# Full-height last-key products, exponentials split around the key copies, and two maxima moved up in a perceiver block

## The edit

The last key's value row and probability row get 128 partitions in place of one; GpSimd zeroes both once at the start, and the loads and copies still write only partition 0. The product for the last key then runs over all 128 rows. Eight of the sixteen decay exponentials are issued between and behind the key copies 1 to 3 (two, two and four of them), in all steps but the fourth of each group. The first two maxima go ahead of the second, third and fourth addition.

```diff
-        last_row = take(2, D, rows=1)
-        last_probT = take(2, D, rows=1)
+        last_row = take(2, D)
+        last_probT = take(2, D)
...
+            sp.wait_ge(pad_zero, 1)
             sp.wait_ge(q_evac, 2 * DB)
             load_diag(0, 0)
...
             pool.memset(q_diag[:, :, :, :, :], 0.0).then_inc(diag_zero, 1)
+            pool.memset(last_row, 0.0).then_inc(pad_zero, 1)
+            pool.memset(last_probT, 0.0).then_inc(pad_zero, 1)
...
                         if i == 1 and ahead:
                             context_var(b + 2, p)
+                        if i == 0 and attend:
+                            maxima(b, p, (0, 1))
...
-                if attend:
+                if attend and not before:
                     maxima(b, p, (0, 1))
...
-            def decay_exp(h, m):
+            def decay_exp(h, m, states):
                 act.wait_ge(dt_ready, h + 1)
                 at_least(act, state_ready, h * DB + m)
-                for n in range(NS):
+                for n in states:
...
-                    for m in range(1, DB):
+                for m in range(1, DB):
+                    if attend:
                         key_out(b, p, m)
+                    if now and r != 3:
+                        decay_exp(*now, range(m * 2 - 2, m * 2 + (2 if m == DB - 1 else 0)))
...
                 if now:
-                    decay_exp(*now)
+                    decay_exp(*now, range(0 if r == 3 else 8, NS))
...
             act.wait_ge(over_zeroed, 16)
+            act.wait_ge(pad_zero, 2)
             context_out(0, 0)
...
-                    ins = mm(Y0[:, cols], last_row[0:1, p, cols], last_probT[0:1, p, cols], start=False, stop=True)
+                    ins = mm(Y0[:, cols], last_row[:, p, cols], last_probT[:, p, cols], start=False, stop=True)
```

More of the change, by code:

```diff
@@ L241, in perceiver_block @@
         diag_zero = sem("diag_zero")
+        pad_zero = sem("pad_zero")
         par_loaded = sem("par_loaded")
```

## What the kernel has to compute

```python
def xattn(x, xf, ...):                       # xf: 32 x 257 x 384
    q = (layernorm(x) @ q_w + q_b).reshape(B, T, H, dh)      # H = 16, dh = 32
    k = (layernorm(xf) @ k_w + k_b).reshape(B, N, H, dh)     # N = 257
    v = (layernorm(xf) @ v_w + v_b).reshape(B, N, H, dh)
    att = jnp.einsum('bthd,bnhd->btnh', q, k) / np.sqrt(dh)
    w = jax.nn.softmax(att, axis=2)
    return jnp.einsum('btnh,bnhd->bthd', w, v).reshape(B, T, D)

def ssm_step(h, inp):                        # after delta = softplus(x @ Wd + bd)
    xt, dt, Bt, Ct = inp
    h = jnp.exp(dt[..., None] * A) * h + (dt * xt)[..., None] * Bt[:, None, :]
    return h, jnp.einsum('bdn,bn->bd', h, Ct) + xt * D_skip

x = x + xattn(layernorm(x), ctx)
x = x + ssm(layernorm(x))
x = x + ffn(layernorm(x))                    # top 2 of 8 experts, and a shared one
```

## Where the time went without the edit

| | before |
|---|---|
| median of 3 runs | 1458.68 us (1458.05 to 1463.01) |
| profiled execution: time, span | 1458.7 us, 1456.9 us |
| PE (TensorE matmul) busy | 1298.2 us, 89% of the span |
| PEld (TensorE weight load) busy | 974.6 us, 67% |
| DVE (VectorE) busy | 935.4 us, 64% |
| ACT (ScalarE) busy | 718.7 us, 49% |
| POOL (GpSimd) busy | 91.1 us, 6% |
| chain that ended last | PE 69%, DVE 17%, issue 6%, ACT 5% |

### Its profile

How to read it: one execution, slowest core, us unless ns; L and a number is a source line. 1 busy time by engine, 2 the same in 40 slices (tenths; PEclk the granted TensorE clock), 3 DMA queues, 4 the chain that set the end, 5 groups by cost and what they waited for, 6 DMA issues and landing times.

```text
span 1456.9 us, 19891 instructions
## 1 busy us (share of the span) xinstructions
PE 1298.2 (89%) x6502; PEld 974.6 (67%) x6503; DVE 935.4 (64%) x1403; ACT 718.7 (49%) x1726; POOL 91.1 (6%) x141
## 2 busy tenths in 40 slices
PE   3899999989999898999956779979999999999980
PEld 1477776767667676766734324368989889898880
DVE  7132348888887987888799951224546546566663
ACT  1244456667576666767654510114445434455550
POOL 4000000000000000000000003000000000000004
PEclk9999999999999999999967789999999999999995
DMA  5010020200202011020131006213636646467646
GB/s 214 13 41 26 15 84 26 82 16 24 84 15 83 24 44 54 13 83 16 59 119 58 1 5 219 65 45 121 201 109 212 213 130 191 130 203 221 207 135 191
DMA packets 153818, 138.14 MB, mean 95 GB/s; under 512 B 25139, under 2 KB 126821, under 8 KB 151589
## 3 DMA queue, kind: packets, MB, share of 16 engines
q1 hardware_dynamic: 150148, 125.22, 27.2%
q0 software_dynamic: 3616, 12.23, 2.4%
HBM read 122.54 MB, written 12.78 MB: 93 GB/s over the span
## 4 chain that ended last, share of the span: by engine, by line
PE 69%; DVE 17%; issue 6%; ACT 5%; DMA 1%; POOL 1%; DVEq 0%; POOLq 0%; SPq 0%; ACTq 0%
PE T L1520 10%; PE K L1520 10%; PE K L1349 9%; PE S L1528 8%; PE K L1341 8%; DVE work L782 3%; PE Y L1386 3%; PE S L1359 3%; DVE work L788 3%; DVE work L763 2%; PE Y L1387 2%; PE Y L1528 2%; PE K L1295 2%; DVE work L776 2%; ACT work L1141 2%
## 5 line engine op out<-in xcount | busy, mean ns | idle before, releaser
L999 DVE TENSOR_TENSOR w_part<-ffn,w_part 128x1536 fp32r<-128x1536 f32 x91 | 159.7, 1756 | 91.0 <-ACT w_part L1247 90.5
L1341 PE MATMUL K<-work 128*128 128x257 f32 x768 | 182.1, 395 | 0.0
L1349 PE MATMUL K<-work 128*128 128x512 f32 x384 | 170.0, 592 | 0.0
L1520 PE MATMUL T<-xgT,w_part 128*128 128x256 f32 (+1 forms) x1056 | 157.3, 299 | 10.3 <-issue 6.9
L1341 PEld LDWEIGHTS K<-work 128*128 128x128 f32 x768 | 148.7, 200 | 24.5 <-ACT work L1104 2.8
L1520 PEld LDWEIGHTS T<-xgT,w_part 128*128 128x128 f32 x1056 | 149.9, 191 | 20.8 <-issue 12.5
L1141 ACT ACTIVATE work<-work 128x124 f32<-128x124 f32 x512 | 151.0, 384 | 25.9 <-DVE work L782 19.3
L1520 PE MATMUL K<-xgT,w_part 128*128 128x256 f32 (+1 forms) x1056 | 155.4, 296 | 0.0
L782 DVE TENSOR_TENSOR_SCAN work<-work 128x2048 f32<-128x2048 f32 x32 | 141.5, 4421 | 14.7 <-ACT work L1141 14.1
L1247 ACT CAST w_part<-ffn 128x1536 fp32r<-128x1536 f32 x91 | 133.9, 1476 | 26.9 <-PE Y L1528 26.7
L1520 PEld LDWEIGHTS K<-xgT,w_part 128*128 128x128 f32 x1056 | 146.1, 190 | 0.0
(11 more groups left out here) (193 smaller groups left out, 1742.2 us busy)
## 6 DMA issues: line engine op xcount, KB each, us to landing
ffn<-in_L_ffn_Wg SPq DMA_DIRECT2D x91, 256.0 KB, 2.9
ffn<-in_L_ffn_Wu SPq DMA_DIRECT2D x91, 256.0 KB, 3.2
ffn<-in_L_ffn_Wd SPq DMA_DIRECT2D x91, 256.0 KB, 3.6
work<-bc_scratch SPq DMA_DIRECT2D x16, 1024.0 KB, 4.7
work<-in_ctx SPq DMA_DIRECT2D x32, 384.0 KB, 3.2
ffn<-slot_rows SPq DMA_DIRECT2D x9, 768.0 KB, 4.5
slot_outs<-y_out SPq DMA_DIRECT2D x8, 512.0 KB, 3.5
x_sb<-in_x SPq DMA_DIRECT2D x2, 1024.0 KB, 7.8
```

The costliest lines, as they stand in the source:

```text
L999: dve.tensor_tensor(w_part[:, c % WS, 1, :, :], w_raw[:, c % WS, :, :], w_part[:, c % WS, 0, :, :], ALU.subtract).then_inc(w_low, 1)
L1341: ins = mm(KV[m % 2][:, 0:N], k_w_sb[:, c, m * P:(m + 1) * P], ctxT[:, p, c, 0:N], start=(c == 0), stop=(c == CB - 1))
L1349: ins = mm(KV[n % 2][:, :], ctxT[:, p, c, n * P:(n + 1) * P], v_w_sb[:, c, :], start=(c == 0), stop=(c == CB - 1))
L1520: ins = mm(dst[c % 2][:, 0:width], w_part[:, c % WS, a, i, k * P:(k + 1) * P], xgT[:, b, k, 0:width], start=(k == 0 and a + b == 0), stop= ...
```

## A guess before measuring

TensorE, busy 93.64 of 100 us, was taken as nearly the limit of the 32 attention and state space steps. 1458.7 less 50 and 8 gave 1400.7; fills give back about 1: 1402 us, range 1384 to 1424.

## Timing with the edit

New time over old: 0.9739, so faster.

| | before | after |
|---|---|---|
| median | 1458.61 us (1458.05 to 1463.01) | 1421.38 us (1420.25 to 1422.86) |
| profiled execution: time, span | 1458.7 us, 1456.9 us | 1421.5 us, 1419.8 us |
| PE busy, share of the span | 1298.2 us, 89% | 1246.9 us, 88% |
| DVE busy | 935.4 us, 64% | 932.6 us, 66% |
| ACT busy | 718.7 us, 49% | 716.4 us, 50% |

The ratio is 0.9739, with a 95% interval of 0.9718 to 0.976: 37.2 us less. All of it lies in the steps of attention: the last output copy begins at 711.60 us in place of 748.61, 37.0 us earlier.

What follows compares the result with a forecast made beforehand.

Steps and rivals of the forecast that it cites:

- The price of the breaks: TensorE's output products: 0.39 us a block lost at changes between 128-row and one-row operands, 1.6 us a step.
- About 50 us over 32 steps: Attention and state space steps: zero rows end TensorE's breaks, 1.6 us a step, about 50 us over 32 steps.
- They come no earlier than the scores: Early maxima cut TensorE's 1.99 us wait only partly; with split exponentials 0.3 us a step, some 25 steps, 8 us.
- The split as a use of ScalarE's gaps: Eight exponentials, 2.35 us, leave the stretch ahead of the scan for gaps in which ScalarE waits for keys.
- The way to the other side: Early exponentials wait for the last scan, TensorE idles 2 us more in 25 steps, breaks stay: about 1500 us; slower 0.03.
- The two fills at the start: Zeroing the last key's value and probability rows at the start gives back about 1 us.

Runs made afterwards that it cites:

- both orders alone: The kernel before with only the split exponentials and the early maxima, one-row products kept: 1456.05 us against 1459.74, ratio 0.9971.

## Review

### Why the prediction was right in direction and range, and wrong in most of its terms

The kernel went from 1458.6 to 1421.4 us; 1402 was forecast, between 1384 and 1424. The main cause, outright: the zero rows take about 1.5 us a step off TensorE by ending its breaks between 128-row and one-row operands, and the early maxima let the rest of the loop follow. The zero rows alone gave 19.5 us (1440.2 us); zero rows with the early maxima gave 47.6 us (1412.5 against 1460.1); the split exponentials, which complete the change, took about 9 us of that back (1421.4).

- **The price of the breaks: right.** Forecast were 0.39 us a block, 1.6 us a step. A block's output went from 1.05 to 0.67 us, and three of the first steps, in which TensorE alone sets the pace, from 18.26 to 16.76 us each. With the one-row products moved together in pairs, so that the height changes four times a step in place of eight, the kernel took 1450.1 us, half of the gain of the zero rows alone, for the same passes: the break belongs to the change of height. One reading was loose: the 0.41 us at the one-row passes run from their start, and 0.23 of them are the passes' own; the other half of the break lies ahead of them (0.64 us from a block's first pass to them, 0.44 with zero rows).
- **"About 50 us over 32 steps": this step failed.** It took TensorE's 93.64 busy us in 100 to mean that every step would shorten by what TensorE saves. With the zero rows alone a group of four steps fell by 2.0 us on average of the 6 saved. What was saved came back as waits of TensorE. Over all steps it waited 21.9 us for the first softmax exponentials, before 11.2, and 23.7 us for normalised contexts, before 15.6. In one third step, for example, it waited 1.13 us ahead of its second pair of score products, where there had been no wait, because the exponentials had waited for maxima that stood behind the small additions. The loop through VectorE and ScalarE was nearly as long as TensorE's, and took over at once.
- **"They come no earlier than the scores", 0.3 us a step for the two orders: wrong in size, and of different sign for the two.** The scores of the shortened TensorE did come earlier, so the maxima's new place counted: on top of the zero rows they gave some 28 us (1440.2 to 1412.5), TensorE's waits for the first softmax exponentials fell from 21.9 to 1.0 us, and third steps, which had come down to 23.33 us, went on to 21.94, all of it TensorE's work. Both orders without the zero rows gave only 3.7 us; the maxima by themselves were not run.
- **The split as a use of ScalarE's gaps: wrong.** ScalarE did wait for keys, but exponentials put between the last key copy and the softmax exponentials delay the latter. In a second step of a group, where four copies of state space outputs stand there too, it costs up to 18.90 - 17.75 = 1.15 us, 6.6 us over the seven groups, and in the last step of attention some 4.5 us more (14.03 against 9.50); the first steps of the groups give some 2 us back.
- **The way to the other side** was early exponentials that wait for the last scan. It does not come in the steps that have keys, of which 25 were to lose 2 us each. ScalarE's three waits for a scan, 7.3 us in all, come after the last keys, and such waits are there without the split too, 6.8 us in all. One of them costs with the split: 3.77 us in the last step, now ahead of the transposed probabilities.
- **The fourth step** gained 0.16 us in the whole change (20.41 to 20.25). Its saved time turned into TensorE's wait for the next normalised context, 4.31 us where it was 2.96. With that context normalised earlier, this wait fell to 1.65 us and the scores waited instead (1423.8 us in all). With half of the scan left out, and 8.35 us less VectorE work in a group, the context wait stayed at 4.31 us and the group at 81.75. So VectorE's total work does not hold the step; what stands ahead of the context in its queue does, 10.7 us up to the end of the normalisation (443.63 to 454.32 us), with one wait of 0.46 us. Whether less work there would help is not shown. Two paths end almost together; no run shortened both, and what that would give stays open.
- **The two fills at the start**, forecast at 1 us, are not shown: the first outputs begin at 97.93 us, before at 97.33, but without fills they also began at 97.95 (both orders alone) and 98.05 (one-row products paired).

The total came close because errors offset each other: of the zero rows' time not all could be had, the maxima were worth far more than forecast, and the split was a loss. That 1421 still lay within 1384 to 1424 owes as much to this as to the reading of the breaks.

### What to carry to other kernels

A one-row operand between full-height ones cost TensorE a break at each change of height; padding it with zeros removed the breaks, and putting the one-row products side by side removed half of them, neither at a cost in passes. When an engine that looks like the limit is shortened, look for the loop that comes next before adding up its savings: here the first part's time was to be had only after one operation on another engine was moved up. And work put into an engine's gap is free only if what follows it in that queue is not awaited by someone else, in every step of the loop and also in its last ones.

### What the runs showed of the hardware

- A change between 128-row and one-row operands of TensorE cost 0.18 us: the 24 passes of a step's outputs took 4.11 us with eight changes, 3.45 with four, 2.68 with none. The Trainium skill, TensorEngine Tiling (Array Packing), section Tiling Modes, Key Properties, states that changing the tiling mode, not just the tile, drains the engine. The 0.18 us a change would fit that if a one-row operand counts as another mode, which no run here shows.
- A wait of TensorE cost more than its length. In the first step of a group TensorE waits for the normalised context, and in that wait or just behind it the granted clock fell from 2.4 to 1.2 GHz for some us (454.79 to 458.20 us after, for example). The 24 key passes there took 6.50 to 7.41 us before and 6.38 to 7.06 after, where a step at a clock of 1.00 has 5.37. The loss did not follow the wait's length: before, with waits of 2.81 to 2.96 us, the granted clock of these steps averaged now 0.93, now 0.86 or 0.87; after, with 4.16 to 4.31 us, 0.92.
- VectorE showed 73.80 us busy of a group's 81.74, and taking 8.35 us of scan away from there did not shorten the group (81.75 us). A high busy share did not make it the limit.
